# Group norm and attention over 16 images: projection parts before the first maxima tile in odd steps, half transposes for a batch's last pair, next x normalised in halves

## The edit

Three things change their place; the amount of arithmetic is the same.

- One part of a projection comes ahead of the first tile of maxima in steps 7, 9, 11 and 13 (V_LEAD, Y_LEAD). The three parts of a later pair's first projection are spread over steps 13, 14 and 15 (before: 14 and 15). The second output projection takes steps 11, 12 and 13 (before: 12 and 13), and the first pair of a batch has the same places as the others (before: tables of its own).
- Outputs of a batch's last pair are transposed by half, the first half in steps 0 and 1 of the next pair, the second in steps 7 and 8 (before: this was done at the end of the kernel alone).
- The next x is normalised in halves of 512 columns (before: 1024 at once), and normalising, splitting and statistics stand at other steps.

```diff
-        QK_PARTS = {14: ((0, 0),), 15: ((0, 1), (0, 2)), 0: ((1, 0),), 1: ((1, 1), (1, 2)),
+        QK_PARTS = {13: ((0, 0),), 14: ((0, 1),), 15: ((0, 2),), 0: ((1, 0),), 1: ((1, 1), (1, 2)),
                     2: ((2, 0),), 3: ((2, 1), (2, 2)), 4: ((3, 0),), 5: ((3, 1), (3, 2))}
+        QK_NEXT = 13
-        V_PARTS = {5: range(0, 2), 6: range(2, 6), 7: range(6, 8), 9: range(8, 10), 10: range(10, 13), 11: range(13, 16)}
+        V_LEAD = {7: (6,)}
+        V_PARTS = {5: (0, 1), 6: (2, 3, 4, 5), 7: (7,), 9: (8, 9), 10: (10, 11, 12), 11: (13, 14, 15)}
...
-        OT_AT = (7, 8)
-        Y_PARTS = {7: ((0, 0),), 8: ((0, 1),), 9: ((0, 2),), 12: ((1, 0),), 13: ((1, 1), (1, 2))}
+        OT_AT, HALF_OT_AT = (7, 8), ((0, 1), (7, 8))
+        Y_LEAD = {9: ((0, 2),), 11: ((1, 0),), 13: ((1, 2),)}
+        Y_PARTS = {7: ((0, 0),), 8: ((0, 1),), 12: ((1, 1),)}
         Y_END = {10: 0, 14: 1}
-        Y_PARTS_FIRST = {7: ((0, 0),), 8: ((0, 1),), 11: ((0, 2),), 13: ((1, 0), (1, 1), (1, 2))}
-        Y_END_FIRST = {12: 0, 14: 1}
...
-        XS_AT = ((0, 9), (1, 5), (1, 11), (2, 5))
-        X_HI_AT = ((0, 10), (1, 8), (1, 12), (2, 8))
-        X_LO_AT = (((0, 13), (0, 15)), ((1, 9), (1, 10)), ((1, 13), (1, 15)), ((2, 9), (2, 11)))
-        STATS_AT = ((1, 3), (2, 3), (2, 7), (2, 15))
-        CHANNEL_AT, MEAN_AT = (2, 15), (3, 1)
-        RSTD_AT = ((3, 5), (3, 5), (3, 7), (3, 9), (3, 9))
+        XS_AT = (((0, 5), (0, 5)), ((1, 5), (1, 5)), ((1, 12), (1, 14)), ((2, 5), (2, 5)))
+        X_HI_AT = ((0, 7), (1, 7), (1, 15), (2, 7))
+        X_LO_AT = (((1, 0), (1, 1)), ((1, 8), (1, 10)), ((2, 0), (2, 1)), ((2, 8), (2, 10)))
+        STATS_AT = ((1, 3), (2, 3), (2, 6), (3, 1))
+        CHANNEL_AT, MEAN_AT = (3, 1), (3, 2)
+        RSTD_AT = ((3, 7), (3, 7), (3, 8), (3, 10), (3, 10))
+        XS_FIRST, X_HI_FIRST, X_LO_FIRST = (((0, 9), (0, 9)), *XS_AT[1:]), ((0, 10), *X_HI_AT[1:]), (((0, 13), (0, 15)), *X_LO_AT[1:])
...
+        def halved(pair):
+            return pair % PAIRS == PAIRS - 1 or pair == ALL_PAIRS - 2
+        def placed(pair, half):
+            count = OT_PLACED * sum(halved(i) == halved(pair) for i in range(pair + 1))
+            return (ot_half[half] if halved(pair) else ot_placed), count
...
-                if t in OT_AT and 0 < g < LAST:
+                if g > 0 and not halved(g - 1) and t in OT_AT:
                     transpose_outputs(g - 1, OT_AT.index(t))
                 for half in range(HALVES):
-                    if (g, half) in ((LAST, 0), (LAST, 1), (LAST + 1, 0)) and t in HALF_OT_AT[half]:
+                    if g > 0 and halved(g - 1) and t in HALF_OT_AT[half] and (g, half) != (ALL_PAIRS, 1):
                         transpose_half(g - 1, HALF_OT_AT[half].index(t), half)
...
+            def next_values(g, t, parts):
+                for part in parts:
+                    if part == 0:
+                        wait(pe, qk_lo, 4 * (g + 1) + 3)
+                    elif part == NT:
+                        wait(pe, v_ready, 2 * (g + 1) + 1)
+                    project_v(g + 1, part, G[0])
+            def last_projection(g, b, p, parts):
+                for half, part in parts:
+                    if half == part == 0:
+                        wait(pe, qk_lo, 4 * (g + 1) + 4 if g + 1 < ALL_PAIRS else 0)
+                        wait(pe, y_evac, 2 * CT * (b - 1) + 2 * p)
+                        wait(pe, *placed(PAIRS * b - 2, 0))
+                    elif part == 0:
+                        wait(pe, y_evac, 2 * CT * (b - 1) + 2 * p + 1)
+                    elif part == 2:
+                        wait(pe, *placed(PAIRS * b - 1, half))
+                    project_out(b - 1, 2 * p + half, part, G[1])
...
                 if t % 2 == 0 and in_units(n - TURNED):
                     unit_values(n - TURNED)
+                if has_next:
+                    next_values(g, t, V_LEAD.get(t, ()))
+                if 0 < b < BATCH:
+                    last_projection(g, b, p, Y_LEAD.get(t, ()))
                 tiles = MAX_TILES.get(t, ()) if has_next else ()
                 for i in tiles[:1]:
...
                     max_tile(g + 1, i, M)
...
+                    next_values(g, t, V_PARTS.get(t, ()))
                 if 0 < b < BATCH:
+                    last_projection(g, b, p, Y_PARTS.get(t, ()))
                 for i in tiles[1:]:
                     max_tile(g + 1, i, M)
...
-            def normalise(b, t):
+            def normalise(b, t, half):
+                cols = slice(half * BANK, (half + 1) * BANK)
                 wait(dve, xh_ready, 2 * (CT * b + t - (b == 0)))
-                nc.vector.tensor_scalar(xs_of(b, t)[:, :], xin[:, t, :], gn[:, GMEAN, t:t + 1], gn[:, RSTD, t:t + 1],
+                nc.vector.tensor_scalar(xs_of(b, t)[:, cols], xin[:, t, cols], gn[:, GMEAN, t:t + 1], gn[:, RSTD, t:t + 1],
                                         ALU.subtract, ALU.mult).then_inc(xs_done, 1)
```

More of the change, by code:

```diff
@@ L194, in groupnorm_attention @@
         on_hi, on_lo, ot_placed = sem("on_hi"), sem("on_lo"), sem("ot_placed")
+        ot_half = [sem("ot_half0"), sem("ot_half1")]
         OT_PLACED = 2 * 16
-        ot_last = [sem("ot_last0"), sem("ot_last1")]
         end_turned, end_hi, end_lo = sem("end_turned"), sem("end_hi"), sem("end_lo")
@@ L231, in groupnorm_attention @@
         ON_HI, ON_LO = {14: 0, 6: 1}, {15: 0, 7: 1}
-        OT_AT = (7, 8)
-        Y_PARTS = {7: ((0, 0),), 8: ((0, 1),), 9: ((0, 2),), 12: ((1, 0),), 13: ((1, 1), (1, 2))}
+        OT_AT, HALF_OT_AT = (7, 8), ((0, 1), (7, 8))
+        Y_LEAD = {9: ((0, 2),), 11: ((1, 0),), 13: ((1, 2),)}
+        Y_PARTS = {7: ((0, 0),), 8: ((0, 1),), 12: ((1, 1),)}
         Y_END = {10: 0, 14: 1}
-        Y_PARTS_FIRST = {7: ((0, 0),), 8: ((0, 1),), 11: ((0, 2),), 13: ((1, 0), (1, 1), (1, 2))}
-        Y_END_FIRST = {12: 0, 14: 1}
         RES_LOAD_AT, STORE_AT = 1, 15
         LAST = ALL_PAIRS - 1
-        MOST_AT = {(LAST, 2): (0, 0), (LAST, 4): (1, 0), (LAST, 6): (2, 0), (LAST, 8): (3, 0),
+        MOST_AT = {(LAST, 3): (0, 0), (LAST, 5): (1, 0), (LAST, 7): (2, 0), (LAST, 9): (3, 0),
                    (LAST, 11): (0, 1), (LAST, 13): (1, 1), (LAST, 15): (2, 1), (LAST + 1, 1): (3, 1)}
         BIAS_AT = {(LAST - 1, 1): 0, (LAST - 1, 2): 1, (LAST - 1, 5): 2, (LAST - 1, 6): 3}
-        HALF_OT_AT = ((0, 1), OT_AT)
         MOST = list(MOST_AT.values())
         END = [(t, half) for half in range(2) for t in range(CT)]
-        XS_AT = ((0, 9), (1, 5), (1, 11), (2, 5))
-        X_HI_AT = ((0, 10), (1, 8), (1, 12), (2, 8))
-        X_LO_AT = (((0, 13), (0, 15)), ((1, 9), (1, 10)), ((1, 13), (1, 15)), ((2, 9), (2, 11)))
-        STATS_AT = ((1, 3), (2, 3), (2, 7), (2, 15))
-        CHANNEL_AT, MEAN_AT = (2, 15), (3, 1)
-        RSTD_AT = ((3, 5), (3, 5), (3, 7), (3, 9), (3, 9))
+        XS_AT = (((0, 5), (0, 5)), ((1, 5), (1, 5)), ((1, 12), (1, 14)), ((2, 5), (2, 5)))
[5 more added lines that the diff above has]
+        XS_FIRST, X_HI_FIRST, X_LO_FIRST = (((0, 9), (0, 9)), *XS_AT[1:]), ((0, 10), *X_HI_AT[1:]), (((0, 13), (0, 15)), *X_LO_AT[1:])
         FIRST_STATS_AT = ((0, 1), (0, 1), (0, 3), (0, 3))
@@ L274, in bank_of, with xs_at @@
             return G[group % 2]
+        def xs_at(b):
+            return XS_AT if b else XS_FIRST
         def behind(pos, steps):
@@ L335, in load_x @@
             def load_x(b, t):
-                wait(sp, xs_done, CT * (b - 1) + t + 1)
+                wait(sp, xs_done, HALVES * (CT * (b - 1) + t + 1))
                 sp.dma_start(xin[:, t, :], x_d[b, t]).then_inc(x_loaded[t], 16)
@@ L350, in transpose_half @@
                     "p (t n) -> p t n", n=P)
-                sp.dma_start_transpose(dst, onh[:, part, tiles, :].rearrange("p t n -> p (t n)")).then_inc(ot_last[half], 16)
+                sp.dma_start_transpose(dst, onh[:, part, tiles, :].rearrange("p t n -> p (t n)")).then_inc(ot_half[half], 16)
             def turn_hi(n):
@@ L444, in _ @@
                     store(b - 1, p, yb[:, :])
-                if (p, t - 1) in XS_AT and b + 2 < BATCH:
-                    load_x(b + 2, XS_AT.index((p, t - 1)))
+                for i in range(CT):
+                    if (p, t) == behind(xs_at(b)[i][1], 1) and b + 2 < BATCH:
+                        load_x(b + 2, i)
             for i, (t, half) in enumerate(END):
@@ L618, in project_most @@
                     wait(pe, v_ready, 2 * ALL_PAIRS)
-                    wait(pe, ot_placed, OT_PLACED * (LAST - 1))
+                    wait(pe, *placed(LAST - 2, 0))
                 elif i == 1:
@@ L622, in project_most @@
                 if i % CT == 0:
-                    wait(pe, ot_last[half], OT_PLACED)
+                    wait(pe, *placed(LAST - 1, half))
                 wait(pe, most_done, i - 1)
@@ L644, in project_end @@
                 if i == 0:
-                    pe.wait_ge(ot_last[0], 2 * OT_PLACED)
+                    wait(pe, *placed(LAST, 0))
                     pe.wait_ge(most_done, len(MOST))
@@ L734, in _ @@
```

(49 more changed lines are left out.)

## The computation

```python
# x: (16, 512, 32, 32) float32, 8 heads, d = 64, n = 1024
x_norm = group_norm32(x, gamma, beta)
qkv = jnp.einsum('oc,bchw->bohw', w_qkv, x_norm) + b_qkv[None, :, None, None]
q, k, v = jnp.split(qkv, 3, axis=1)              # each to (b, 8, 64, 1024)
attn = jnp.einsum('bhdn,bhdm->bhnm', q, k) * scale
attn = jax.nn.softmax(attn, axis=-1)
out = jnp.einsum('bhnm,bhdm->bhdn', attn, v).reshape(b, c, h, w)
proj = jnp.einsum('oc,bchw->bohw', w_proj, out) + b_proj[None, :, None, None]
return x + proj
```

## Where the time went without the edit

| | |
|---|---|
| median of 3 runs | 3456.91 us (3453.78 to 3457.22) |
| the profiled execution | 3454.75 us, span 3453.0 us |
| PE (matmul) busy | 3303.4 us, 96% |
| PEld (weight loads) busy | 2030.5 us, 59% |
| ACT busy | 2770.8 us, 80% |
| POOL busy | 2570.9 us, 74% |
| DVE busy | 2289.3 us, 66% |
| granted TensorE clock, mean | 0.991 of full speed |

### Profiler output for the unedited kernel

How to read it: one execution, slowest core, us unless ns; L and a number is a source line. 1 busy time by engine, 2 the same in 40 slices (tenths; PEclk the granted TensorE clock), 3 DMA queues, 4 the chain that set the end, 5 groups by cost and what they waited for, 6 DMA issues and landing times.

```text
span 3453.0 us, 100998 instructions
## 1 busy us (share of the span) xinstructions
PE 3303.4 (96%) x40728; PEld 2030.5 (59%) x40728; DVE 2289.3 (66%) x4002; ACT 2770.8 (80%) x4094; POOL 2570.9 (74%) x2235
## 2 busy tenths in 40 slices
PE   3899999999999999999999999999999999999998
PEld 2555566566566566565565565665665665665665
DVE  7776675766766676675766767666666766756664
ACT  4688878788788788888888788788888888788785
POOL 5477777777777777777777777777777777777776
PEclk7999999999999999999999999999999999999999
DMA  3587877778787897787877788787877887777785
GB/s 104 97 152 129 163 146 150 161 151 156 147 159 154 143 168 144 155 155 148 155 153 157 144 160 156 144 167 144 157 153 150 156 149 160 142 151 143 136 153 127
DMA packets 1342545, 512.65 MB, mean 148 GB/s; under 512 B 1241472, under 2 KB 1290624, under 8 KB 1342080
## 3 DMA queue, kind: packets, MB, share of 16 engines
q1 hardware_dynamic: 1342080, 506.19, 76.9%
HBM read 69.74 MB, written 33.55 MB: 30 GB/s over the span
## 4 chain that ended last, share of the span: by engine, by line
PE 86%; DVE 10%; issue 2%; ACT 1%; POOL 0%; SPq 0%; DMA 0%; DVEq 0%; ACTq 0%; POOLq 0%
PE G L478 17%; PE F L557 12%; PE G L606 9%; PE G L508 9%; PE M L520 7%; PE O L563 7%; PE O L565 6%; PE O L564 6%; PE S L537 6%; PE S L538 6%; DVE mx L1037 2%; DVE fmx L1027 1%; DVE xh L1001 1%; DVE yb L1082 1%; DVE bnst L940 1%
## 5 line engine op out<-in xcount | busy, mean ns | idle before, releaser
L1390 POOL TENSOR_TENSOR flo<-f,fhi 128x512 f16<-128x512 f32 x1024 | 1184.1, 1178 | 495.8 <-ACT f L847 491.8
L1383 POOL TENSOR_TENSOR plo<-p,phi 128x512 f16<-128x512 f32 x1024 | 1212.5, 1184 | 343.4 <-ACT p L836 341.6
L1027 DVE TENSOR_REDUCE fmx<-F 128x1 f32<-128x1024 f32 x512 | 625.7, 1222 | 610.7 <-PE F L557 609.9
L1037 DVE TENSOR_REDUCE mx<-M 128x1 f32<-128x512 f32 x1016 | 699.0, 688 | 383.3 <-PE M L520 382.5
L836 ACT ACTIVATE phi<-S 128x512 f16<-128x512 f32 x1024 | 621.3, 607 | 351.4 <-PE S L538 351.3
L478 PE MATMUL G<-xh,wT 128*128 128x512 f16 x3072 | 748.7, 380 | 5.4 <-DVE xh L1001 5.4
L836 ACT ACTIVATE p<-S 128x512 f32<-128x512 f32 x1024 | 623.6, 609 | 0.0
L845 ACT ACTIVATE fhi<-F,fbias 128x1024 f16<-128x1024 f32 x512 | 572.6, 1118 | 29.7 <-DVE fbias L1029 29.6
L847 ACT ACTIVATE f<-F,fbias 128x1024 f32<-128x1024 f32 x512 | 576.2, 1125 | 0.0
L557 PE MATMUL F<-qk 128*128 128x512 f16 x2048 | 526.4, 379 | 4.9 <-ACT f L847 4.7
L563 PE MATMUL O<-vb,phi 128*128 128x65 f16 x4096 | 477.0, 194 | 2.0 <-POOL plo L1383 1.5
(11 more groups left out here) (133 smaller groups left out, 5446.6 us busy)
## 6 DMA issues: line engine op xcount, KB each, us to landing
xin<-in_x_dram SPq DMA_DIRECT2D x64, 512.0 KB, 4.3
qk<-qkhi SPq DMA_DIRECT2D x256, 128.0 KB, 3.0
qk<-qkhi SPq DMA_DIRECT2D x512, 64.0 KB, 2.1
yb<-in_x_dram SPq DMA_DIRECT2D x60, 512.0 KB, 3.7
out_dram<-yb SPq DMA_DIRECT2D x60, 512.0 KB, 3.0
qk<-qklo SPq DMA_DIRECT2D x128, 128.0 KB, 2.7
qk<-qklo SPq DMA_DIRECT2D x256, 64.0 KB, 2.2
fhiT<-fhi SPq DMA_TRANSPOSE x512, 3.1
```

Source lines behind the costliest of these rows:

```text
L1027: nc.vector.tensor_reduce(fmx[:, n % 2:n % 2 + 1], F[:, :], AX.X, ALU.max, negate=True).then_inc(f_max, 1)
L1037: nc.vector.reduce_max(mx2[:, t, half:half + 1], bank[:, :], AX.X).then_inc(reduced, 1)
L1383: nc.gpsimd.tensor_tensor(plo[:, s % 2, :], p32[:, s % 2, :], phi[:, s % 2, :], ALU.subtract).then_inc(plo_done, 1)
L1390: lo = nc.gpsimd.tensor_tensor(flo[:, n % 2, cols], f32[:, cols], fhi[:, n % 2, cols], ALU.subtract)
```

## Forecast, written ahead of the run

TensorE sets the pace, stalling on single bank M. First pairs (15 of 1.7 us) and others (45 of 0.8) give 62 us, normalising perhaps 5, new waits take some 15: about 50 us gained, 3406 us, range 3376 to 3438.

## Measured

The edit saved 1.4% of the run time.

The changed kernel took 3405.43 us (median, 3403.86 to 3409.83), the kernel before 3455.35 us beside it: a ratio of 0.9859, 95% interval 0.9842 to 0.9876, so 50 us or 1.4% faster. The forecast was 3406 us.

What follows compares the result with a forecast made beforehand.

Steps and rivals of the forecast that it cites:

- What bounds the kernel: Whole kernel: TensorE sets the pace and stalls on single bank M; maxima tiles' weight loads idle 196.3 us, 347 times.
- Covering the waits of odd first tiles: Steps 9, 11 and 13: a projection part ahead of the first tile gives back about 0.3, 0.3 and 0.9 us.
- What is lost again between the tiles: Steps 9 and 13: about 0.85 to 1.0 us left between tiles, under 1.18; about 0.2 us lost in each.
- First pairs: First pair of each batch: 1.7 us gained in each of 15, with a part moved into step 12 (0.7 us).
- Other pairs, 0.8 us each for the parts ahead: The 45 pairs that are not first: 0.8 us gained in each, step 13 estimated smaller there.
- the 62 us of the forecast: All pairs: the sum of 1.7 us in each of 15 first pairs and 0.8 us in each of 45 others.
- Normalising elsewhere, "may add 5 us": Normalising at step 5, where no maxima run, moves 0.95 us of VectorE from steps 9 and 11; may add 5 us.
- New waits elsewhere, some 15 us: Elsewhere in the kernel: new waits take some 15 us of the gain back.
- the forecast's own counter-argument: Smaller gaps in steps 9 and 13, and transposes heading SyncE's queue in steps 0 and 1, outweigh leads: about 3475 us.

## Afterwards

### Why the prediction was right in its sum, and where its terms were off

A gap here is time in which the stream of matmuls stands still: the start of one matmul, less the start of the one before and the time of that one's columns at 2.4 GHz. Gaps by step are sums over images 1 to 15. A tile is a tile of maxima, two to a step, the first and the second.

**What bounds the kernel: right.** The forecast was that TensorE sets the pace and stalls on the one PSUM bank of the maxima tiles. Over eight kernels of 3402 to 3468 us the span less the gaps is 3288.6 to 3290.9 us, so the gain is gaps closed: 162.9 us of them before, 111.5 after. First tiles of the steps gave 39.6 us, second tiles 7.5, the second head's scores 5.6, the transposes of the maxima 2.2, the end of the kernel 2.7; waits ahead of the first head's scores and values cost 6.5 more.

**The main cause** of the 50 us is a combination. The new step tables with the half transposes alone gave 9 to 10 us (3446.3 us measured, 3455 to 3456 before). Over these, the parts ahead of the first tiles alone gave 2 more (3444.5, within the spread of the runs), the new places of the x work alone lost 24 (3470.1), and both together gained 41 (3405.4). The x work delays VectorE's reductions, and its new places put that delay mostly ahead of first tiles of odd steps, where a projection part hides it; the old places put more of it ahead of second tiles and of step 15, where too little work stands to hide it. The gaps say the same: with the new places the parts ahead took first tiles from 104.0 to 17.5 us and cost 23.6 at second tiles; with the old ones they took 59.1 to 15.2 and cost 39.0.

**Covering the waits of odd first tiles: right, sized somewhat too high.** In steps 9, 11 and 13 their gaps went from 52.6 us to 0; 7.8 us at step 7 and 5.3 in image 0, which has no outputs to project yet, came anew. The forecast said 0.3, 0.3 and 0.9 us for a first pair; the gaps that went were 0.17, 0.25 and 0.77.

**What is lost again between the tiles: right but for step 9 of first pairs.** About 0.2 us at each of steps 9 and 13 was forecast; 0.28 and 0.1 us were measured, but first pairs had the 0.28 at step 9 before the change too and lost nothing there. How near this is to the edge was shown by taking the projection part from between the tiles of step 13: 0.95 us lost in each of 60 pairs, 3441.8 us.

**First pairs: right.** A gain of 1.7 us each was forecast; a first pair went from 52.70 to 51.24 us. The part moved into step 12 closed 0.87 us of it (0.7 forecast), and the new wait at step 7 took 0.5 back. With their old tables and whole transposes back alone the kernel took 3428.7 us, so the two are worth 23 of the 50 us.

**Other pairs, 0.8 us each for the parts ahead: about half of it.** They gained 0.34, 1.10 and 0.70 us, 0.71 on average, but the tiles that the forecast counted, those of steps 9, 11 and 13, gave only 0.39 of it (34.7 us gained at first tiles and 17.0 lost at second ones, over 45 pairs). The rest came from elsewhere, mostly from the second tile of step 12 in third pairs (9.6 to 1.3 us), from step 15 there (8.4 to 2.1) and from the second head's scores in fourth pairs (8.6 to 2.9). That the 62 us of the forecast were so nearly met is in part luck.

**Normalising elsewhere, "may add 5 us": wrong.** This is the term that failed. With the x work alone put back the kernel took 3444.5 us, so in this change its places are worth 39 us. Only one of the two pieces went to step 5, where no maxima run; the one of step 11 went in halves to steps 12 and 14, where they do. And two things were missed. The statistics left step 15 of the third pair just as that step lost the projection part that had hidden them (19.6 against 2.1 us of gaps). And small group norm steps left step 9 of the fourth pair just as the part between its tiles went ahead of them (9.0 against 0 us at step 10). These steps are long where GpSimd is at work: a copy of 128x4 elements took 1.08 us (median) there and 0.17 in its new place. The estimate for the parts ahead took each wait by itself, and so held in its 62 us what only the x work's new places made safe: the same reordering put alone into the kernel before made it slower, 3464.6 us, ratio 1.0029. The sum came out because both were in the change.

**New waits elsewhere, some 15 us: too low.** The query placement that comes too late in step 7 of first pairs costs 7.8 us, the waits ahead of the first head's scores and values 6.5 more, and 5.3 us in image 0 and 4.0 at step 15 of second pairs (1.4 to 5.4) come to that, 24 us in all. The first is the forecast's own counter-argument at work: half transposes at the head of the SyncE queue take 1.2 to 1.3 us each to issue, and the queries landed 0.93 us after the scores of step 7 had started, not 1.61 us before. The transposes' share of the 7.8 us was not measured apart from the new tables. Either way it is far from the 70 us that a time of 3475 us would have needed.

### What to carry to other kernels

When one buffer alternates between a producer and a consumer, count the producer's own work on both sides of each use: moving work ahead of one use takes it from before the next, and a side that then lasts less than the turn of the buffer (here 1.18 us) loses the difference. Count also what else the consumer does in that stretch, since work moved on either engine alone can lose (here 15 us slower than before with only VectorE's work and the tables moved, 10 us slower with only TensorE's order changed) where the two moved together gain 50. Check a gain by the gaps in the stream of matmuls, not by the busy share, and look at the DMA queue when new transfers are put at its head.

### What the runs showed of the hardware that was not expected

- The time of the whole kernel is the matmul stream at the granted clock plus its gaps, to within 2.3 us of 3290 in eight traces (the first 108 us or so counted as they are). Where nothing else delays it, one tile follows another through the same bank, with its reduction between, in 1.16 to 1.18 us: 0.69 us of it is the reduction.
- A VectorE operation on 128x4 elements of the group norm took 0.15 to 0.2 us or up to 1.19 us, more than a reduction of 128x512 (0.69 us). All 106 of the kernel before that took over 0.2 us ended within 0.03 us after a GpSimd operation. Moved to other steps, the group norm took 60.5 us of VectorE in all instead of 104.8.
- Issuing one transposing DMA of the outputs takes SyncE's queue about as long for a half (512 columns) as for a whole: a median of 1.27 against 1.33 us in the changed kernel, so cutting it in two doubles what it costs the queue.
